# Where the two directions meet, the path rows and the last products: PSUM sums, a shifted label, another queue, another engine

## What was changed

- The ends of the two directions are added in a PSUM bank: four products per lane instead of two, all accumulating on a bank that a product of zeros opens. VectorE then reads the sums of 511 ways from PSUM, and the copy, the memset and the two additions are gone.
- The table of places carries the label in its low bits; the label comes out by one shift instead of a second pass over the table.
- The last block's masks of lanes 0 to 3 come by one load from DRAM, lanes 4 to 6 by moves on the sync queue, and lane 7 alone by ScalarE's queue (before: lanes 0 to 5 one move each on the sync queue, lanes 6 and 7 on ScalarE's). The ends of lanes 5 to 7 are collected behind the last group's differences.
- The reversal of the second direction's token order moves ahead of the label chain: ScalarE writes two reversed copies (`upsum`, `turned`) in four half-partition instructions, the tables are reversed in the constants, and VectorE writes `path` itself; ScalarE's 16 copies of path rows are gone.
- The products of `x` with the identity go ahead of the label products; 12 warming products instead of 8 in the entry chain, 4 instead of 5 behind it; the label products use 4 banks instead of 6.
- At the end, the down products of tile 40 go ahead of the last turned sums, unit 13 is added on GpSimd instead of by products, `x1` is added on VectorE with the last copy instead of by products, and the low and high parts of tile 40 are made ahead of tile 41's silu and product.

```diff
@@ -60,7 +60,7 @@
           (0, 12, 2), (0, 14, 2), (1, 12, 4), (0, 16, 2), (0, 18, 1), (1, 16, 3)]
-GAP_LOWS = 3
+GAP_LOWS = 2
 LATE_LOWS = [10]
@@ -77,7 +77,8 @@
 SCALED_RING = 3
-MAP_BANKS = 6
+MAP_BANKS = 4
+LAST_ROWS = 4
@@ -86,7 +87,7 @@
 V_SCORES, V_WIDE = 7, 11
-SCALE_FIRST = (0, UNITS - 3)
+SCALE_FIRST = (0, UNITS - 3, UNITS - 2)
 MIX = -1
@@ -121,7 +122,7 @@
     if v >= V_TOTAL - 4:
-        return V_TOTAL - 1 + max(0, v - (V_TOTAL - 3))
+        return V_TOTAL if v == V_TOTAL - 1 else V_TOTAL - 1
     h, e, m, w = tile_of(v)
@@ -153,7 +154,7 @@
-    return 0 < u % EXPERTS and u < UNITS - 3
+    return 0 < u % EXPERTS and u < UNITS - 2
@@ -190,7 +191,7 @@
           const32, const16, const_meet, dist_dram, sign_dram, score_dram, out):
-    F32, F16, F32R = mybir.dt.float32, mybir.dt.float16, mybir.dt.float32r
+    F32, F16, F32R, U32 = mybir.dt.float32, mybir.dt.float16, mybir.dt.float32r, mybir.dt.uint32
     ALU, ACT, AX = mybir.AluOpType, mybir.ActivationFunctionType, mybir.AxisListType
@@ -275,7 +276,7 @@
         q = sb("q", [P, BLOCK])
-        traced = sb("traced", [P, BLOCK, ROWS], F16)
+        turned = sb("turned", [P, BLOCK, ROWS], F16)
         path = sb("path", [P, BLOCK, ROWS], F32R)
@@ -326,7 +327,7 @@
         turned_ready = sem("turned_ready")
-        bb_psum, table_in, ends_psum, met, traced_ready = map(sem, ("bb_psum", "table_in", "ends_psum", "met", "traced_ready"))
+        bb_psum, table_in, ends_psum, met, turned_in = map(sem, ("bb_psum", "table_in", "ends_psum", "met", "turned_in"))
         signs_stored = [sem(f"signs_stored_{i}") for i in range(4)]
@@ -413,11 +414,11 @@
-        def mask_load(block):
+        def mask_load(block, lanes=LANES):
             src = bass.AP(sign_dram.tensor, (block * BLOCK + 1) * K_ROW,
-                          [[SLOT * K_ROWS * K_ROW, PROBLEMS], [(K_ROWS + LAG) * K_ROW, LANES], [1, BLOCK * K_ROW]])
-            return masks[block:P:BLOCKS].rearrange("g l r j m -> g l (r j m)"), src
+                          [[SLOT * K_ROWS * K_ROW, PROBLEMS], [(K_ROWS + LAG) * K_ROW, lanes], [1, BLOCK * K_ROW]])
+            return masks[block:P:BLOCKS, 0:lanes].rearrange("g l r j m -> g l (r j m)"), src
@@ -444,9 +445,9 @@
         meeting = slice(0, PROBLEMS)
-        place, place_label = xnT[meeting, 0, 0:2 * ROWS], xnT[meeting, 0, 2 * ROWS:4 * ROWS]
-        is_best, total = ctxsq[meeting, 0:2 * ROWS], ctxsq[meeting, 2 * ROWS:4 * ROWS]
-        ranked, ends = xnT[meeting, 1, 0:2 * ROWS], xnT[meeting, 1, 2 * ROWS:3 * ROWS]
+        WAYS = 2 * ROWS - 1
+        place, total = xnT[meeting, 0, 0:WAYS], bank[5][meeting, 0:WAYS]
+        is_best, ranked = ctxsq[meeting, 0:WAYS], xnT[meeting, 1, 0:WAYS]
@@ -467,7 +468,7 @@
                 sp.dma_start(*lanes_load(lane)).then_inc(lane_in[lane], 16)
-            sp.dma_start(xnT[meeting, 0, :], const_meet).then_inc(table_in, 16)
+            sp.dma_start(xnT[meeting, 0, 0:2 * ROWS], const_meet).then_inc(table_in, 16)
             for lane in range(LANES):
@@ -485,7 +486,9 @@
                         sp.dma_start(*mask_load(block)).then_inc(masks_in, 16)
-                for lane in range(LANES - 2):
+                if last_group(BLOCKS - 1, LAST_ROWS - 1) == group:
+                    sp.dma_start(*mask_load(BLOCKS - 1, LAST_ROWS)).then_inc(last_in, 16)
+                for lane in range(LAST_ROWS, LANES - 1):
                     if last_group(BLOCKS - 1, lane) == group + 1:
@@ -531,15 +534,15 @@
-            pool.wait_ge(up_label_ready, 1)
+            pool.wait_ge(up_label_ready, 2)
             pool.wait_ge(c16_in, 16)
 ...
             pool.wait_ge(upsum_ready, 1)
-            pool.wait_ge(copied, BLOCK + 1)
-            nc.gpsimd.tensor_tensor(out=exit2[:], in0=upsum[:], in1=signs[:, :, 0, :], op=ALU.mult).then_inc(exit_ready, 1)
+            pool.wait_ge(turned_in, 2)
+            nc.gpsimd.tensor_tensor(out=exit2[:], in0=upsum[:], in1=turned[:], op=ALU.mult).then_inc(exit_ready, 1)
             pool.wait_ge(xn2_ready, TILES)
@@ -652,8 +655,7 @@
             sc.wait_ge(signs_ready, 2 * GROUPS)
-            for lane in range(LANES - 2, LANES):
-                sc.dma_start(*last_move(lane)).then_inc(last_in, 16)
+            sc.dma_start(*last_move(LANES - 1)).then_inc(last_in, 16)
             for i in range(SWEEP_LOWS, SWEEP_LOWS + GAP_LOWS):
@@ -662,7 +664,7 @@
             sc.wait_ge(masks_in, 16 * (BLOCKS - 1))
-            sc.wait_ge(last_in, 16 * LANES)
+            sc.wait_ge(last_in, 16 * (LANES - LAST_ROWS + 1))
             copy_signs(0, slice(0, 1))
@@ -672,14 +674,14 @@
             sc.wait_ge(copied, BLOCK + 1)
-            nc.scalar.activation(upsum[:], signs[:, :, 1, :], ACT.Copy, scale=0.5 * LABEL).then_inc(up_label_ready, 1)
+            def by_token(dst, plane, scale, done):
+                nc.scalar.activation(dst[0:P // 2], signs[0:P // 2, :, plane, :], ACT.Copy, scale=scale).then_inc(done, 1)
+                nc.scalar.activation(dst[P // 2:P], signs[P // 2:P, :, plane, ::-1], ACT.Copy, scale=scale).then_inc(done, 1)
+            by_token(upsum, 1, 0.5 * LABEL, up_label_ready)
+            by_token(turned, 0, 1.0, turned_in)
             for i in range(SWEEP_LOWS + GAP_LOWS + BLOCK - 1, len(PIECES)):
                 move_low(i)
-            for r in range(BLOCK - 1, -1, -1):
-                sc.wait_ge(traced_ready, BLOCK - r)
-                nc.scalar.activation(path[0:P // 2, r, :], traced[0:P // 2, r, :], ACT.Copy).then_inc(path_ready, 1)
-                nc.scalar.activation(path[P // 2:P, r, :], traced[P // 2:P, r, ::-1], ACT.Copy).then_inc(path_ready, 1)
@@ -722,11 +724,13 @@
                         nc.scalar.activation(mix_sum[:], bank[7][:], ACT.Copy).then_inc(mix_ready, 1)
+                if v == V_TOTAL - 1:
+                    high_part(v - 1)
                 if v < V_TOTAL:
 ...
                     high_tokens(1)
-                if 1 <= v <= V_TOTAL and v != 2:
+                if 1 <= v <= V_TOTAL and v not in (2, V_TOTAL - 1):
                     high_part(v - 1)
@@ -840,25 +844,17 @@
             link(nc.vector.tensor_copy(lab[:, 0, 1:ROWS + 1], half16(c16, H_LABEL)))
-            dve.wait_ge(ends_psum, 2 * LANES)
+            dve.wait_ge(ends_psum, LANES)
             dve.wait_ge(table_in, 16)
-            link(nc.vector.tensor_copy(ends, bank[5][0:PROBLEMS, 0:ROWS]))
-            link(nc.vector.memset(total[:, 2 * ROWS - 1:2 * ROWS], FAR))
-            nc.vector.tensor_tensor(out=total[:, 0:ROWS], in0=ends, in1=bank[5][0:PROBLEMS, ROWS:2 * ROWS], op=ALU.add)\
-                .then_inc(dve_step, 1)
-            steps[0] += 1
-            link(nc.vector.tensor_tensor(out=total[:, ROWS:2 * ROWS - 1], in0=ends[:, 0:ROWS - 1],
-                                         in1=bank[5][0:PROBLEMS, ROWS + 1:2 * ROWS], op=ALU.add))
             link(nc.vector.tensor_reduce(out=cheapest[:], in_=total, axis=AX.X, op=ALU.min))
 ...
                                                 op0=ALU.mult, op1=ALU.max, accum_out=top_place[:]))
-            nc.vector.scalar_tensor_tensor(out=ranked, in0=place, scalar=top_place[:, 0:1],
-                                           in1=place_label, op0=ALU.is_equal, op1=ALU.mult,
-                                           accum_out=entry[:, BLOCKS - 1:BLOCKS]).then_inc(met, 1)
+            nc.vector.tensor_scalar(entry[:, BLOCKS - 1:BLOCKS].bitcast(U32), top_place[:].bitcast(U32), 15, None, ALU.logical_shift_left)\
+                .then_inc(met, 1)
             dve.wait_ge(met, 1)
             dve.wait_ge(masks_in, 16 * (BLOCKS - 1))
-            dve.wait_ge(last_in, 16 * LANES)
+            dve.wait_ge(last_in, 16 * (LANES - LAST_ROWS + 1))
             for r in range(BLOCK):
@@ -894,8 +890,8 @@
             def path_row(r):
-                nc.vector.scalar_tensor_tensor(out=traced[:, r, :], in0=half16(c16, H_TWICE4), scalar=q[:, r:r + 1],
-                                               in1=within[:, r, :], op0=ALU.is_gt, op1=ALU.mult).then_inc(traced_ready, 1)
+                nc.vector.scalar_tensor_tensor(out=path[:, r, :], in0=half16(c16, H_TWICE4), scalar=q[:, r:r + 1],
+                                               in1=within[:, r, :], op0=ALU.is_gt, op1=ALU.mult).then_inc(path_ready, 1)
@@ -1066,20 +1062,22 @@
                 dve.wait_ge(last_psum, side + 1)
-                nc.vector.tensor_copy(result[:, tiles, :], bank[2 * side][:, 0:2 * P].rearrange("p (b d) -> p b d", b=2))\
-                    .then_inc(result_ready, 1)
+                nc.vector.tensor_tensor(out=result[:, tiles, :], in0=bank[2 * side][:, 0:2 * P].rearrange("p (b d) -> p b d", b=2),
+                                        in1=x1[:, tiles, :], op=ALU.add).then_inc(result_ready, 1)
 ...
                         scale(u)
+                if v == V_TOTAL - 1:
+                    low_part(v - 1)
                 if v < V_TOTAL:
 ...
                     keep_logits(0)
-                if 1 <= v <= V_TOTAL and v != 2:
```

(62 more changed lines are left out.)

## The computation

```
D = pairwise_euclidean(ctx, layernorm(x))            # 4 x 256 x 256
R[i, j] = D[i, j] + min(R[i-1, j], R[i, j-1], R[i-1, j-1])
path = backtrack(R, from the last corner)            # argmin of diagonal, up, left at each step
expanded[j] += ctx[i]   for each (i, j) on the path
x = x + tanh(g_xattn) * expanded
h = layernorm(x)
out = sum_e score_e(h) * down_e(silu(gate_e(h)) * up_e(h))     # 8 experts, inner width 336
x = x + tanh(g_ffn) * out
```

## The kernel as it stood

| | before |
|---|---|
| median of 3 runs | 245.48 us (244.69 to 246.26) |
| profiled execution, its time and its span | 246.74 us, 244.8 us |
| mean granted TensorE clock | 0.937 |
| PE busy | 197.5 us (81%) |
| DVE (VectorE) busy | 200.0 us (82%) |
| ACT (ScalarE) busy | 124.4 us (51%) |
| POOL (GpSimd) busy | 33.9 us (14%) |
| chain that ended last | DVE 43%, PE 39%, issue 6%, DMA 4%, ACT 4%, SPq 2% |

### Profiler output for the unedited kernel

The page is one execution under the profiler, slowest core; times in us unless marked ns, Lnnn a source line. Parts: engine busy times, 40 slices in busy tenths (PEclk is TensorE's granted clock), DMA queues, the critical chain, the costliest instruction groups (busy, mean ns, idle before and its releaser), DMA issues.

```text
span 244.8 us, 3321 instructions
## 1 busy us (share of the span) xinstructions
PE 197.5 (81%) x846; PEld 139.6 (57%) x846; DVE 200.0 (82%) x883; ACT 124.4 (51%) x227; POOL 33.9 (14%) x27
## 2 busy tenths in 40 slices
PE   7960465668678788955399999999998999999995
PEld 2550333445446357522147567677785778878884
DVE  2881678999999998897885796989689998999973
ACT  2250044465965735691057197965354664555640
POOL 8000000000000000005800010004444220222400
PEclk9996579995999999995979999999999999999999
DMA  6036659921112112000000000004357041411201
GB/s 220 0 101 140 91 174 375 365 84 46 54 44 64 42 59 68 18 0 0 4 0 0 0 0 0 1 29 152 129 175 214 15 114 47 129 43 43 84 2 46
DMA packets 13836, 19.39 MB, mean 79 GB/s; under 512 B 1714, under 2 KB 9458, under 8 KB 13562
## 3 DMA queue, kind: packets, MB, share of 16 engines
q1 hardware_dynamic: 13498, 18.52, 25.0%
q10 hardware_dynamic: 320, 0.67, 0.8%
HBM read 15.28 MB, written 3.83 MB: 78 GB/s over the span
## 4 chain that ended last, share of the span: by engine, by line
DVE 43%; PE 39%; issue 6%; DMA 4%; ACT 4%; SPq 2%; ACTq 0%; DVEq 0%; POOL 0%; POOLq 0%
DVE ring L832 10%; PE bank L1242 8%; PE bank L1244 8%; PE bank L1243 8%; DVE mring L827 7%; DVE mring L825 7%; PE bank L1113 4%; DMA Dk<-dist_dram 4%; DVE act L1021 3%; DVE act_lo L1035 3%; DVE lab L874 2%; DVE junk L886 2%; SPq L469 2%; DVE DT L807 2%; PE bank L1225 2%
## 5 line engine op out<-in xcount | busy, mean ns | idle before, releaser
L1151 PE MATMUL bank<-ring,c 128*128 128x256 f32 (+2 forms) x80 | 27.0, 423 | 30.6 <-DVE ring L832 30.6
L707 ACT ACTIVATE silu<-bank 128x512 f32<-128x512 f32 x42 | 25.0, 598 | 31.4 <-PE bank L1244 31.3
L832 DVE TENSOR_TENSOR_SCAN ring<-mring,Dk 128x33 f32<-128x33 f32 x142 | 32.2, 227 | 8.2 <-DMA Dk<-dist_dram 8.0
L605 ACT ACTIVATE K<-bank,c 128x256 f16<-128x256 f32 (+2 forms) x40 | 17.6, 509 | 41.0 <-PE bank L1152 41.0
L1151 PEld LDWEIGHTS bank<-ring,c 128*128 128x128 f32 x80 | 14.7, 208 | 40.7 <-DVE ring L832 27.3
L1021 DVE TENSOR_TENSOR act<-silu,bank 128x512 f32<-128x512 f32 x42 | 28.7, 685 | 10.4 <-ACT silu L707 8.1
L1242 PE MATMUL bank<-xT_hi,gu_hi 128*128 128x512 f32 x82 | 34.0, 415 | 1.4 <-DVE act L1026 0.8
L1035 DVE TENSOR_TENSOR act_lo<-act,act_hi 128x512 fp32r<-128x512 f32 x42 | 33.1, 790 | 0.2 <-ACT act_hi L713 0.2
L1243 PE MATMUL bank<-xT_lo,gu_hi 128*128 128x512 f32 x82 | 32.5, 396 | 0.0
L1244 PE MATMUL bank<-xT_hi,gu_lo 128*128 128x512 f32 x82 | 32.3, 394 | 0.0
L825 DVE TENSOR_TENSOR mring<-ring 128x32 f32<-128x32 f32 x142 | 27.5, 193 | 5.9
(11 more groups left out here) (184 smaller groups left out, 347.4 us busy)
## 6 DMA issues: line engine op xcount, KB each, us to landing
score_wide<-score_dram SPq DMA_DIRECT2D x16, 256.0 KB, 3.2
gu_w<-w_gu SPq DMA_DIRECT2D x1, 2688.0 KB, 11.6
sign_dram<-K SPq DMA_DIRECT2D x16, 128.0 KB, 1.7
dn_w<-w_down SPq DMA_DIRECT2D x1, 1344.0 KB, 15.2
score_mix<-score_dram SPq DMA_DIRECT2D x8, 160.0 KB, 3.3
dist_dram<-DT SPq DMA_DIRECT2D x4, 256.0 KB, 2.4
Dk<-dist_dram SPq DMA_DIRECT2D x8, 128.0 KB
masks<-sign_dram SPq DMA_DIRECT2D x15, 64.0 KB
```

The lines of the kernel that those rows point to most:

```text
L707: nc.scalar.activation(silu[:, v % 2, :], bank[v % 2][:], ACT.Silu).then_inc(silu_ready, 1)
L832: nc.vector.tensor_tensor_scan(out=ring[:, u, :], data0=mring[:, u, :], data1=Dk[:, :, t], initial=FAR, op0=ALU.min, op1=ALU.add)\
L1151: mm(dst, ident, left, start=True, stop=False)
```

## On the chip

Faster: a run takes 1.1% less time than it did.

The kernel after takes 242.59 us (median of 4 runs, 242.28 to 243.02), before it took 245.38 us in the same comparison: a ratio of 0.9889, 95% interval 0.9855 to 0.9923. The profiled execution took 242.87 us with a span of 241.0 us.

What follows compares the result with a forecast made beforehand. Three stretches with separate limits: the last mask move at the meeting, TensorE on the path, the last tile's low part at the end. 245.48 + 0.4 - 1.9 - 1.2 = 242.8 us, range 241.6 to 244.2.

Steps and rivals of the forecast that it cites:

- the stage behind the last path row: Path: products of `x` moved ahead, path products follow VectorE's rows, ending about 0.95 us behind the last: -1.9 us.
- GpSimd's later input: Path: GpSimd's input `turned` comes later, but with its slack should not delay the rows; no size given.
- The rival: Path products start at low clock, 1.87 us a row, ending near 139.6: about 249 us; slower by over 1%: 0.05.
- the meeting: First label step waits for the last mask move; sync queue gets one more load and two moves: +0.4 us.
- the queue's last issue: Meeting, sync queue: last issue starts near 100.3 and lands near 102.2 instead of 101.8.
- VectorE's arithmetic at the meeting: Meeting: the four operations and half pass removed free only time covered by the wait for the last mask move.
- the end: Last tile: fewer products in TensorE's queue ahead of it, products end near 239.2 instead of 240.27: -1.2 us.
- the last tile would wait only for its low part: End: `x1`, turned unit 13 and tile 40's down products out of the way; low part ready at 238.3.

## Looking back

### Why the total was right, and which of its terms were not

**The main cause** of the 1.1% is the stage behind the last path row, -1.90 us of about -2.7. Before, the products that use the last path row ended long after VectorE had written it, for two reasons that ran side by side: the products of `x` with the identity ran ahead of them in 3.58 us, mostly at a granted clock of 0.50 (1.2 GHz), and each row went through two ScalarE copies. After, TensorE waits for VectorE, and the statistics begin 0.87 us behind the last row instead of 2.77. With the products of `x` put back behind the entry product, and with 8 warming products ahead of it instead of 12, they took 3.73 us at 0.50 and the stage was 2.80 us, though the copies were gone; with the copies put back alone it was 1.79 us. Each reason by itself would have kept the stage long.

**The prediction had this term at -1.9 us, and it came so.** It said that the path products were held back by the four products of `x` at the low clock, and would follow VectorE's rows at 0.93 us a row once these had gone ahead. It did not say that the removal of ScalarE's copies is needed for it; they are worth 0.92 us of it. It also took the place of the products and their low clock as one. With them put back alone they ran at 1.00 in 1.98 us and the stage was 0.88 us: of the two, the clock at which they run decides. The path products themselves ran at 1.00 in all these kernels; TensorE needs 0.93 us a row against VectorE's 1.06 and makes up some 0.9 us over the rows. A first path product 0.69 us behind its row is within that, one 2.61 us behind it, as in the kernel before, is not. That GpSimd's later input would not delay the rows held: GpSimd's product was done at 120.04, and the first path comparison that reads it started at 122.09. The rival, that the path products stay at the low clock with pauses between rows, did not come about: the clock was 1.00 from 122.4 on.

**The step that failed most: the meeting (from the end of the sweep to the first label step), predicted +0.4 us, measured -0.73.** The prediction took the sync queue's issue of the last load of masks (block 14) as fixed in time and added one load and two moves behind it. It overlooked what the change takes out ahead of it: two mask moves stood in that queue before the last store of signs and held it by 1.2 us, and the load waits for this store. Without them the load was issued 1.01 us behind the sweep instead of 2.02, and the queue's last issue started 2.93 us behind the sweep (98.32), not 3.9 as forecast (100.3 less 96.44). The prediction also took this queue for the one that ended last before. In the trace that was ScalarE's: its second move was issued 3.56 us behind the sweep and landed at 101.77, while the sync queue's last was issued 2.70 us behind it. After, ScalarE's one move is issued at 1.81 us, and the sync queue's last move, which lands at 99.99, ends the wait. With the old distribution of the moves put back alone, ScalarE's second move was last again (issued 3.0 us behind the sweep) and the stage grew by 0.42 us. The other 0.31 us goes with ScalarE's moves starting 1.81 us behind the sweep instead of 2.37, since the last differences no longer wait for the lane ends on TensorE; that order put back alone, with the new moves, cost only 0.13 us, as the sync queue was later. The prediction also took VectorE's arithmetic at the meeting as covered by the wait. That held for the kernel before, where the label was found at 101.29 and the masks came at 101.77. After, the label is found at 99.84 and the last mask lands at 99.99. The old arithmetic took 4.02 us from its first operation and the new 2.34 (97.50 to 99.84), so with the old one the stage would be about 6.1 us (97.50 + 4.02 less 95.39), an estimate from these rows that was not run. So what was off the path had to shrink with the wait.

**The other mis-sized term: the end, predicted -1.2 us, measured -0.53.** The prediction said that the last tile would wait only for its low part. That part was ready 2.76 us behind the start of the silu of tile 41 in both kernels, but the products started 0.59 us later than that (before: 1.08 us, 239.40 less 238.32). Unit 13 is now added on GpSimd, in 1.6 us until 233.85; the turned sums wait for it, the turned unit 14 goes behind them, and 1.81 us of passes stand ahead of the last tile's products. So tile 41's products still wait for their place in TensorE's queue. This is read from the traces; no run took the end apart.

**What the sum did not have: the entry chain (from the last label step to the first path comparison), +0.46 us.** The label products found the clock at 1.00, now that the products of `x` ran ahead of them (-0.29; with these put back behind the entry product the clock there was 0.50 and the stage 9.37 us instead of 9.07). But the clock then fell, and the 12 warming products ran at 0.50 for most of 4.57 us and held the entry product back by 0.75 us. With 8 of them ahead of the entry product and 5 behind it the step from the last entry to the first path comparison was 0.70 us again, and the path products still had the full clock. The prediction left this chain out of its sum; in the kernel before, 8 such products ran at the full clock in 1.90 us.

The errors, -1.1 at the meeting, +0.7 at the end and +0.5 in the entry chain, cancel: -2.7 us forecast, -2.79 measured. That the total of 242.8 us came so close to 242.59 is luck, as only one of its three terms did.

The Trainium skill, "TensorE: Matmul & The Clock Gate", section "What's actually happening", says that the clock's observation runs freely, not from the kernel's start, so that the moment of the change depends on where the first product falls in it. The traces agree as far as they go, though no run tests it: with the same 12 warming products, the step from the last entry to the first path comparison took between 0.70 and 1.84 us in five profiles.

### What to carry to other kernels

When several queues feed one wait, first find the one that lands last: only what leaves that queue is gained, until the next queue is the last. In a queue, what leaves ahead of a store moves the store and all that waits for it, not only what is added behind. When a wait shrinks, look at what ran under it. Price filler work ahead of a short critical product at the low clock too, not only at the high one. When work moves off TensorE onto a slower engine, look at what in TensorE's queue then waits for that engine, and at what stands behind it.

### What the runs showed of the hardware

- A late start of half a microsecond at the full clock is made up within eight path rows. With the products of `x` put back, the first path product started at 124.19, where it started at 123.39 after the change; VectorE's rows lay 0.26 us later in that profile, so it was some 0.5 us late, and the stage behind the last row was 0.88 us against 0.87.
- The granted clock fell once more between 145 and 160 in the profiles of two of the six experiments (mean from 145 to 150: 0.80 with 8 and 5 warming products, 0.89 with the old mask moves) and not in that of the kernel after; both had the way to tile 41's silu 0.7 us longer, 101.75 and 101.68 us. That is the size of the effects that were looked for, so a stage's length was compared only beside its clock.
- For these small transfers the issue was a good part of the time: a mask move took 0.57 to 0.64 us to issue on the sync queue, and 1.67 to 1.81 us from the start of its issue to its landing. On ScalarE's queue the first issue took 1.13 to 1.27 us and a second one 0.57. The Trainium skill, "DMA: Bandwidth & Descriptors", section "Issuing engines are not separate DMA queues", says that several issuing engines save only the sequencer's time for starting them; here that time was on the path, and taking one of two issues off ScalarE's queue was worth 0.42 us.
